# Loads split over two DMA queues, and x and the output stored one row per partition

## The edit

x and the output lie in memory with the 128 rows of a tile as the first dimension, so that the two tiles' rows of one partition lie side by side; the host transposes before and after. The issues of w_qkv's first piece, w_ffn and the columns move from SyncE to the start of ScalarE's program; x, w_qkv's second and third piece, w_out and the stores stay on SyncE.

```diff
-    S, E = x.shape
+    _, QT, E = x.shape
+    S = QT * P
...
-    QT = S // P
...
-    x_tiles = x.rearrange("(q p) e -> p q e", p=P)
-    out_tiles = out.rearrange("(q p) e -> p q e", p=P)
     W_PIECES = ((0, 1), (1, 4), (4, 8))
...
         def _(sp):
-            sp.dma_start(x_sb[:], x_tiles).then_inc(x_loaded, 16)
-            for n, (a, z) in enumerate(W_PIECES):
+            sp.dma_start(x_sb[:], x).then_inc(x_loaded, 16)
+            for n, (a, z) in enumerate(W_PIECES[1:], start=1):
                 sp.dma_start(w_sb[:, a:z], w_qkv[:, a:z]).then_inc(w_loaded[n], 16)
             sp.dma_start(wo_sb[:], w_out).then_inc(wo_loaded, 16)
-            sp.dma_start(wf_sb[:], w_ffn).then_inc(ffn_loaded, 16)
-            sp.dma_start(col_sb[:], columns).then_inc(columns_loaded, 16)
             for f in range(QT):
                 sp.wait_ge(y_ready, f + 1)
-                sp.dma_start(out_tiles[:, QT - 1 - f], y[:, f]).then_inc(stored, 16)
+                sp.dma_start(out[:, QT - 1 - f], y[:, f]).then_inc(stored, 16)
...
         def _(act):
+            a, z = W_PIECES[0]
+            act.dma_start(w_sb[:, a:z], w_qkv[:, a:z]).then_inc(w_loaded[0], 16)
+            act.dma_start(wf_sb[:], w_ffn).then_inc(ffn_loaded, 16)
+            act.dma_start(col_sb[:], columns).then_inc(columns_loaded, 16)
+
             def w_high(n):
...
-    arrays = [{"x": np.ascontiguousarray(x[core]), **shared} for core in range(CORES)]
+    x_tiles = x.reshape(CORES, -1, P, E).transpose(0, 2, 1, 3)
+    arrays = [{"x": np.ascontiguousarray(x_tiles[core]), **shared} for core in range(CORES)]
...
-    out = nc.dram_tensor("out", x.shape[1:], F32, kind="ExternalOutput").ap()
+    out = nc.dram_tensor("out", x_tiles.shape[1:], F32, kind="ExternalOutput").ap()
...
-    return np.stack([r["out"] for r in result.results])
+    return np.stack([r["out"] for r in result.results]).transpose(0, 2, 1, 3).reshape(x.shape)
```

## The program it belongs to

```python
def _L0_attn_ref(x, w_qkv, w_out):
    qkv = jnp.einsum('bse,ehd->bshd', x, w_qkv)
    q, k, v = jnp.split(qkv, 3, axis=-1)
    out = _attention(q, k, v)                 # causal softmax attention, scale 1/sqrt(64)
    return jnp.einsum('bshd,hde->bse', out, w_out)

def _L0_ffn_ref(x, ln1_g, ln1_b, w1, b1, ln2_g, ln2_b, w2, b2):
    h = layer_norm(x, ln1_g, ln1_b)
    h = jnp.einsum('bsd,hd->bsh', h, ternary_quant(w1)) + b1
    h = jax.nn.gelu(h, approximate=False)
    h = layer_norm(h, ln2_g, ln2_b)
    return jnp.einsum('bsh,dh->bsd', h, ternary_quant(w2)) + b2

x = x + _L0_attn_ref(_layernorm(x), w_qkv, w_out)
x = x + _L0_ffn_ref(_layernorm(x), ln1_g, ln1_b, w1, b1, ln2_g, ln2_b, w2, b2)
```

## The kernel as it stood

| what | before |
|---|---|
| time, median of 3 runs (lowest to highest) | 63.24 us (62.87 to 63.65) |
| profiled execution: its own time / its span | 62.38 us / 60.5 us |
| spans of the 8 cores | 59.7 to 60.5 us |
| granted TensorE clock, all cores | 1.0 |
| busy PE / VectorE / ScalarE / GpSimd | 87% / 71% / 61% / 50% |
| bytes read from HBM by this core | 2.83 MB |
| x: issue to landing | 2.4 us |
| one store of 64 KB: issue to landing | 1.7 us |
| columns, 71 KB: issue to landing | 10.4 us |
| chain that ended last: PE / VectorE / DMA | 46% / 22% / 15% |

### Profiler output for the unedited kernel

How to read it: one execution, slowest core, us unless ns; L and a number is a source line. 1 busy time by engine, 2 the same in 40 slices (tenths; PEclk the granted TensorE clock), 3 DMA queues, 4 the chain that set the end, 5 groups by cost and what they waited for, 6 DMA issues and landing times.

```text
span 60.5 us, 1253 instructions; the slowest of 8 cores (59.7 to 60.5 us)
## 1 busy us (share of the span) xinstructions
PE 52.6 (87%) x408; PEld 41.0 (68%) x408; DVE 42.7 (71%) x166; ACT 36.6 (61%) x117; POOL 30.4 (50%) x46
## 2 busy tenths in 40 slices
PE   0999978997789999999998997699999999699900
PEld 0999865666477869697775764466666768589900
DVE  0056448279997989559899999998577877563620
ACT  4302084499787797676875490987677966516100
POOL 5925014089988594738292477487465400303030
PEclk9999999999999999999999999999999999999999
DMA  0599999830000000000000000000000000000101
GB/s 0 141 140 226 319 344 268 276 144 11 0 0 0 0 16 0 5 0 0 0 0 0 11 0 0 0 0 0 0 0 0 0 11 0 0 0 0 41 2 43
DMA packets 1429, 3.02 MB, mean 50 GB/s; under 512 B 144, under 2 KB 912, under 8 KB 1424
## 3 DMA queue, kind: packets, MB, share of 16 engines
q1 hardware_dynamic: 1424, 2.96, 17.3%
HBM read 2.83 MB, written 0.13 MB: 49 GB/s over the span
## 4 chain that ended last, share of the span: by engine, by line
PE 46%; DVE 22%; DMA 15%; issue 5%; ACT 2%; SPq 2%; POOLq 1%; POOL 1%; DVEq 0%
DMA w_sb<-w_qkv 15%; PE bank L754 10%; PE bank L722 8%; PE bank L740 8%; PE bank L775 7%; DVE probs L472 5%; DVE tern L543 4%; DVE clipped L538 3%; PE bank L694 3%; DVE w_lo L436 3%; DVE rounded L533 2%; PE bank L802 2%; PE bank L695 2%; PE bank L696 2%; PE bank L810 2%
## 5 line engine op out<-in xcount | busy, mean ns | idle before, releaser
L290 POOL TENSOR_TENSOR probs<-probs,inv_total 128x512 f32<-128x512 f32 (+1 forms) x15 | 12.7, 845 | 11.4 <-DVE inv_total L479 11.4
L378 ACT ACTIVATE probs<-probs,neg_max 128x256 f32<-128x256 f32 (+1 forms) x32 | 14.6, 457 | 3.5 <-DVE neg_max L472 3.4
L472 DVE CUSTOM_DVE_ANT_0 probs<-bank,mask 128x256 f32<-128x256 f32 (+1 forms) x32 | 10.1, 350 | 1.6 <-PE bank L722 1.5
L386 ACT COPY probsT<-bank 128x256 f32<-128x256 f32 x24 | 8.0, 371 | 4.0 <-PE bank L740 3.9
L754 PE MATMUL bank<-probsT,v_sb 128*64 128x128 f32 x96 | 8.6, 288 | 0.0
L740 PE MATMUL bank<-ident,probs 128*128 128x128 f32 x48 | 8.4, 287 | 0.0
L775 PE MATMUL bank<-wo_sb,outT 128*128 128x128 f32 x32 | 7.0, 307 | 1.0 <-DVE outT L499 1.0
L824 PE MATMUL bank<-ident 128*128 128x128 f32 x32 | 6.2, 369 | 1.4 <-POOL ident L258 1.4
L824 PEld LDWEIGHTS bank<-ident 128*128 128x128 f32 x32 | 5.9, 281 | 1.4 <-POOL ident L258 1.4
L740 PEld LDWEIGHTS bank<-ident,probs 128*128 128x128 f32 x48 | 5.2, 142 | 2.2 <-issue 1.9
L463 DVE TENSOR_TENSOR qk_lo<-bank,qk_hi 128x512 fp32r<-128x512 f32 x7 | 4.8, 686 | 2.6 <-ACT qk_hi L366 2.5
(11 more groups left out here) (102 smaller groups left out, 103.6 us busy)
## 6 DMA issues: line engine op xcount, KB each, us to landing
w_sb<-w_qkv SPq DMA_DIRECT2D x1, 768.0 KB, 9.1
w_sb<-w_qkv SPq DMA_DIRECT2D x1, 576.0 KB, 6.0
wo_sb<-w_out SPq DMA_DIRECT2D x1, 512.0 KB, 10.3
wf_sb<-w_ffn SPq DMA_DIRECT2D x1, 512.0 KB, 11.1
w_sb<-w_qkv SPq DMA_DIRECT2D x1, 192.0 KB, 3.1
x_sb<-x SPq DMA_DIRECT2D x1, 128.0 KB, 2.4
out<-y SPq DMA_DIRECT2D x2, 64.0 KB, 1.7
col_sb<-columns SPq DMA_DIRECT2D x1, 71.0 KB, 10.4
```

The lines of the kernel that those rows point to most:

```text
L290: nc.gpsimd.tensor_tensor(p_, p_, inv_total[:, s].unsqueeze(2).to_broadcast([P, 2, keys(s)]), ALU.mult).then_inc(probs_ready, 1)
L378: nc.scalar.activation(p_, p_, ACT.Exp, bias=neg_max[:, s, h:h + 1], scale=-1.0, accum_out=total[:, s, h:h + 1]).then_inc(exp_done, 1)
L386: nc.scalar.copy(probsT[:, s, cols], ps_T[s][:, cols]).then_inc(probsT_ready, 1)
L472: nc.vector.tensor_tensor_reduce(out=probs[:, s, h, 0:k], in0=ps_score[s][h][:, 0:k], in1=mask[:, 2 * P - k:], scale=1.0, scalar=MASKED, o ...
```

## Measured

New time over old: 1.0274, so slower.

| what | before | after |
|---|---|---|
| time, median of 4 runs (lowest to highest) | 63.05 us (62.34 to 63.65) | 64.41 us (64.19 to 65.50) |
| ratio to before, 95% interval | 1 | 1.0274 (1.0208 to 1.0340) |
| time in a second session | 62.31 us | 64.36 us, ratio 1.0329 (1.0244 to 1.0414) |

The change makes the kernel slower, by 2.7%. In some executions of any of these kernels the cores of one die are drawn out; the ratios leave such executions out, and as the first profiled execution of the changed kernel was one, the rows here are from the second session. That execution took 64.30 us, with a span of 62.4 us on core 6, its slowest, and a lowered clock on some cores.

What follows compares the result with a forecast made beforehand. The prediction took the kernel as bound by its weight load, with the third q/k/v piece's landing setting the end. 1.7 us cost less 0.45 and 0.5 us gave about +0.7 us: 63.9 us, range 62.0 to 65.3 us.

Steps and rivals of the forecast that it cites:

- the likeliest outcome: Whole kernel: time within 2% of before, chance 0.44; faster by over 2% had 0.21, slower by over 2% 0.35.
- a shift of the third piece's landing as a shift of the end: Chain from ScalarE's rounding at 11.37 us through VectorE and TensorE: no gap that could swallow a delay.
- w_ffn's share of the engines: Load of q/k/v pieces: with even sharing, 583 KB more pass before the third piece is complete, 1.7 us.
- an earlier x and the store would give nothing: Start and end of kernel: warm-up matmuls hold TensorE until the transposes, so earlier x gains nothing; neither does the store.
- the sum 1.7 - 0.45 - 0.5 = +0.7 us: Third piece's landing: w_ffn and columns cost 1.7, earlier issue returns 0.45, filled slow stretch 0.5; about 63.9 us.
- the best stretch's 348 GB/s: Weight load: rate of its best stretch, at which 583 KB more were taken to cost 1.7 us.
- an earlier issue: SyncE ahead of the third piece: one issue of 0.42 us leaves, about 0.45 us gained with its gap.
- a slow stretch that a second queue fills: Load from 3.0 to 4.5 us at 149 GB/s: longer x packets and second queue regain at most 0.9, taken 0.5 us.
- The prediction's slower case: Weight load: second queue fills no slow stretch, both pieces delayed 1.7 us or more, 65.0 us; slower by over 2% 0.35.
- the likeliest case: Third piece's landing: 1.7 us cost less 0.45 and 0.5 us, giving 63.9 us; within 2% had chance 0.44.
- credits: Third piece's landing: 0.45 us for an earlier issue and 0.5 us for the filled slow stretch, taken off 1.7 us.

## Review

### Why the prediction was off in size

**The main cause.** Forecast was +0.7 us (63.9 us), with a time within 2% as the likeliest outcome; measured were 64.41 us, 2.7% slower. The change is slower because w_ffn (with the 71 KB of columns, which no run moved without it), issued from ScalarE at 1.2 us and no longer behind the other loads, takes a share of the DMA engines from the second and third piece of w_qkv. On the median core the second piece starts to be used at 9.65 instead of 8.31 us and the third at 12.58 instead of 11.03 us. With w_ffn and the columns alone put back behind the other loads, the two pieces were used at 8.00 and 10.48 us and the kernel took 0.991 of the time before (0.987 to 0.995); with their issue only moved three microseconds later on the same second queue, it took 0.995 (0.991 to 0.999). In the kernel before, moving w_ffn and the columns to ScalarE and nothing else made it 1.052 (1.039 to 1.065).

**What held.** The prediction took a shift of the third piece's landing as a shift of the end. That is what the changed kernel shows where TensorE is kept warm through the gap by eight more warm-up matmuls: the third piece is used 1.57 us later than before (12.60 against 11.03), and the median core is about 1.5 us longer (61.65 against about 60.2). It also said that w_ffn's share of the engines would be the cost, that the same would befall the second piece, and that an earlier x and the store would give nothing. The store takes 1.6 instead of 1.7 us, and x didn't come earlier at all: it is used at 3.98 instead of 3.35 us on the median core, at 3.94 us also with w_ffn and the columns put back, and at 3.46 us with the new layout alone, which measured 62.92 against 62.59 us, not resolved.

**The step that failed: the sum 1.7 - 0.45 - 0.5 = +0.7 us.** Both of its parts were mis-sized.

- The cost of w_ffn and the columns was put at 1.7 us, their 583 KB at the best stretch's 348 GB/s. Between the changed kernel with and without them on the second queue the third piece moves by 2.1 us (12.58 - 10.48), and the second by 1.65 us.
- What comes back was put at 0.95 us: 0.45 us for an earlier issue and 0.5 us for a slow stretch that a second queue fills. With all of the change but w_ffn and the columns, the third piece came only 0.55 us sooner than before (11.03 - 10.48). The earlier issue is there (the third piece is issued at 1.70 instead of 2.25 us), and so is the filled stretch: from 3.0 to 4.5 us the median core of the changed kernel loads at 237 instead of 98 GB/s. But the stretches behind it give that back, at 150, 236 and 296 GB/s from 4.5 to 9.0 us instead of 202, 290 and 320, so that 1.60 MB had been moved by 9.0 us against 1.58 MB before. How the 0.55 us splits between the earlier issue, the layout and the second queue was not separated; the layout alone brought it 0.28 us sooner in its trace.

So the third piece moved by about +1.55 us and not by +0.7 us. Summed over the stretches up to 12.0 us on the slowest core, one queue had moved 2.57 MB before the change and two had moved 2.61 MB after it. The Trainium skill, "DMA: Bandwidth & Descriptors", section "Issuing engines are not separate DMA queues", states that loads started from different engines run on the same 16 DMA engines and interleave, so that spreading them saves only time of issue. The trace agrees as far as the bytes go; what the spreading did change is which load gets them first.

**A term that was missing: TensorE's clock.** Waiting for the late second piece leaves TensorE without work for 1.4 to 2.7 us by core, 2.1 us on the slowest, against 0.4 us on the slowest before. In half of the core spans of three executions its clock then fell from 2.4 to 1.2 GHz, for about 3.4 us on each of the five cores that fell in the profiled one. The fall isn't new with the change, only far more frequent: a mean clock below 0.99 stands in 16 of the 32 core spans of the changed kernel in the second session, and in 11 of the 208 of the kernel before that were measured beside these runs. The spans with a fall are about 0.75 us longer than the others (medians 62.3 and 61.55 us). With the gap filled by warm-up matmuls the clock stayed up and the kernel took 1.024 of the time before, where the change took 1.027 and 1.033 in two sessions. The slowest core's span says that the fall is worth about 0.5 us of the time; the intervals of the ratios overlap, so this size is indicated and not settled. The Trainium skill, "TensorE: Matmul & The Clock Gate", section "Part 1: The HAM clock gate", states that the clock is held by activity and lost when idle. The rows agree that it falls behind the wait; but the length of the wait doesn't decide it alone, as two cores that waited 1.9 and 2.0 us kept the clock and two others that waited 1.9 and 2.0 us lost it.

**The rival that was nearest.** The prediction's slower case, both pieces delayed in full and nothing filled, gave 65.0 us; measured were 64.41 us. It had both pieces late, as they were (by 1.34 and 1.55 us on the median core), where the likeliest case took credits off. One of these was a stretch with unused bandwidth: a second queue did fill it here (237 instead of 98 GB/s on the median core), but the stretches behind it lost nearly as much.

**What stays open.** The forecast had only the third piece on the path to the end, read from the slowest core. Before the change that holds for four of the eight cores; the chain of the other four goes through the second piece. In the changed kernel it goes through the second piece on six cores, the five whose clock fell and one that kept it, and with the gap filled by warm-up matmuls on one. No run separates what each late piece costs, since both came back together. Nor is it shown why w_ffn costs nothing when it is issued at about 4 us, though it still lands 8.9 us after its issue.

### What to carry to other kernels

A load that is needed late must not get a queue of its own early: behind the urgent loads in one queue its place is a priority, in a second queue it competes from its first packet on. Moving only an urgent, small first piece to the second queue, together with the new layout, was worth 0.9% here, and the late load could follow on that queue 3 us later without a loss. When a wait ahead of TensorE grows, look at the granted clock behind it as well, core by core, because the time is that of the slowest core.

### What the runs showed of the hardware

- The two queues did not share by bytes. With only w_ffn and the columns moved to the second queue in the kernel before, x (256 rows of 512 bytes each) waited beside w_ffn (128 rows of 4 KB): x was used at 6.59 instead of 3.35 us, and on the slowest core 512 KB had landed in 6.3 us where x's 128 KB took 6.5 us. The Trainium skill, "DMA: Bandwidth & Descriptors", section "Queues, rings and completion order", states that a DMA engine goes round the queues and drains a whole packet of one before it takes the next. Packets of x's short rows would then fare against those of w_ffn's long rows as seen here, which no run isolates.
- In the changed kernel the same wait of about 2 us left one core at full clock and took another to half: in one execution core 0 waited 2.0 us and stayed at 0.999, core 6 waited 2.1 us and fell, core 2 waited 2.0 us and fell.
